# Gated attention on one core of Trainium2: tiles unrolled into a pipeline, scores per batch in strips of 64 rows

**Trace summary.** How to read it: one execution, slowest core, us unless ns; L and a number is a source line. 1 busy time by engine, 2 the same in 40 slices (tenths; PEclk the granted TensorE clock), 3 DMA queues, 4 the chain that set the end, 5 groups by cost and what they waited for, 6 DMA issues and landing times. The chain is left out here.

```text
span 2267.9 us, 37792 instructions
## 1 busy us (share of the span) xinstructions
PE 1880.4 (83%) x13580; PEld 1244.1 (55%) x13580; DVE 1278.8 (56%) x2477; ACT 914.4 (40%) x1506; POOL 579.1 (26%) x527
## 2 busy tenths in 40 slices
PE   4887887887477775699999999999999999994646
PEld 2554555555355553256749475674947658483434
DVE  7466654566045442487475766647486574752742
ACT  3553565554233331245252533526253252531222
POOL 6122331233033330042150604215060230500210
PEclk9999998999688897889899999989999899995766
DMA  3676454666300004111010201101020120102000
GB/s 123 154 173 153 135 151 112 166 149 183 94 14 7 7 5 168 38 62 60 20 61 29 79 29 50 58 19 61 29 79 29 39 69 17 61 0 62 13 15 21
DMA packets 92541, 158.34 MB, mean 70 GB/s; under 512 B 12177, under 2 KB 83740, under 8 KB 91677
## 3 DMA queue, kind: packets, MB, share of 16 engines
q1 hardware_dynamic: 59070, 104.18, 13.9%
q10 hardware_dynamic: 33376, 52.79, 10.7%
HBM read 133.91 MB, written 23.03 MB: 69 GB/s over the span
## 5 line engine op out<-in xcount | busy, mean ns | idle before, releaser
L1557 DVE TENSOR_TENSOR gqa_work<-gqa_big_ps,gqa_work 128x512 f32<-128x512 f32 x224 | 152.5, 690 | 135.0 <-PE gqa_big_ps L1423 118.8
L1436 PEld LDWEIGHTS gqa_pv_ps<-gqa_v,gqa_work 128*128 128x128 f32 (+1 forms) x1792 | 215.1, 191 | 9.0 <-issue 3.5
L1436 PE MATMUL gqa_pv_ps<-gqa_v,gqa_work 128*128 128x129 f32 (+1 forms) x1792 | 218.0, 275 | 0.0
L1423 PE MATMUL gqa_big_ps<-gqa_q,gqa_k 128*128 128x256 f32 (+1 forms) x896 | 213.0, 381 | 0.0
L1324 ACT ACTIVATE gqa_work<-gqa_work 128x1024 f32<-128x1024 f32 x112 | 118.4, 1057 | 227.3 <-DVE gqa_work L1557 227.3
L1387 PE MATMUL gqa_pv_ps<-gqa_weights_wv,gqa_weights_ctxT 128*128 128x512 f32 x416 | 205.8, 619 | 0.9 <-ACT gqa_v L1255 0.9
L1359 PE MATMUL gqa_big_ps<-gqa_weights_ctxT,gqa_weights_wk 128*128 128x416 f32 (+1 forms) x512 | 196.0, 526 | 8.1 <-DVE gqa_by_sin L1534 8.1
L1534 DVE SCALAR_TENSOR_TENSOR gqa_by_sin<-gqa_big_ps,gqa_norm_w,gqa_sin 64x416 f32<-64x416 f32 (+2 forms) x288 | 190.5, 662 | 6.7
L1193 POOL TENSOR_TENSOR gqa_q<-gqa_q,gqa_by_sin 128x512 f32<-128x512 f32 x16 | 20.3, 1271 | 628.3 <-DVE gqa_by_sin L1534 628.3
L1423 PEld LDWEIGHTS gqa_big_ps<-gqa_q,gqa_k 128*128 128x128 f32 (+1 forms) x896 | 155.2, 183 | 32.1 <-DVE gqa_work L1557 6.9
L1540 DVE TENSOR_REDUCE gqa_peaks<-gqa_big_ps 128x1 f32<-128x416 f32 (+1 forms) x256 | 134.1, 584 | 46.1 <-PE gqa_big_ps L1409 46.1
(11 more groups left out here) (391 smaller groups left out, 3392.1 us busy)
## 6 DMA issues: line engine op xcount, KB each, us to landing
cross_k_stack<-cross_k_spread ACTq DMA_DIRECT2D x32, 672.0 KB, 14.4
gqa_work<-gqa_rstd_rows SPq DMA_DIRECT2D x24, 832.0 KB, 4.9
cross_k_stack<-cross_k_spread ACTq DMA_DIRECT2D x32, 528.8 KB, 9.8
gqa_weights_ctxT<-in_ctxT SPq DMA_DIRECT2D x7, 1601.0 KB, 6.4
cross_k_spread<-cross_k_parts SPq DMA_DIRECT2D x24, 448.0 KB, 6.4
cross_k_spread<-cross_k_parts SPq DMA_DIRECT2D x24, 352.5 KB, 2.8
gqa_pos<-in_pos SPq DMA_DIRECT2D x10, 800.5 KB, 4.2
gqa_work<-gqa_rstd_rows SPq DMA_DIRECT2D x8, 834.0 KB, 4.1
```

The lines of the kernel that those rows point to most:

```text
L1423: mm = pe.matmul(bank[:, g % 2 * 256:g % 2 * 256 + 256], k_sb[:, g, lo:lo + n], q_sb[:, 4 * g:4 * g + 4, :], start=(g % 2 == 0), stop=(g % ...
L1436: mm = pe.matmul(pv_ps[:, i // 3, i % 3 * 129:i % 3 * 129 + 129], prob[0:n, j % SLOTS, i, :], v_sb[0:n, j, i // 2, :], start=(j == 0 and i ...
L1557: v.tensor_tensor(prob[0:n, j % SLOTS, 4 * half:4 * half + 4, :].rearrange("p i k -> p (i k)"), big_ps[0:n, 2 * (j % 2) + half, :], peak_r ...
```

**Old kernel.**

| | us |
|---|---|
| median of three executions (lowest to highest) | 2251.52 (2248.98 to 2262.75) |
| the profiled execution, its own time | 2269.47 |
| span of its trace | 2267.9 |
| gated attention, first TensorE work | at 615.89 |
| the four outputs `gated_y` computed | at 681.3, 743.0, 804.4, 865.9 |
| TensorE busy in the whole span | 1880.4 (83%) |

**Computes.**

```python
x = x + _L0_attn_ref(_layernorm(x, axis=-1), w_qkv, w_o, q_norm_w, q_norm_b, k_norm_w, k_norm_b)

# inside _L0_attn_ref: H, KV, D = 16, 4, 128
qkv = x @ w_qkv.T
qg, k, v = jnp.split(qkv, [2 * H * D, 2 * H * D + KV * D], axis=-1)
q, gate = jnp.split(qg, 2, axis=-1)
...
q = _layernorm(q, q_norm_w, q_norm_b)
k = _layernorm(k, k_norm_w, k_norm_b)
...
q = _rope(q, cos, sin)
k = _rope(k, cos, sin)
k = jnp.repeat(k, H // KV, axis=1)
v = jnp.repeat(v, H // KV, axis=1)
scores = jnp.einsum('bhqd,bhkd->bhqk', q, k) / math.sqrt(D)
causal = jnp.tril(jnp.ones((S, S), bool))
scores = jnp.where(causal[None, None], scores, -jnp.inf)
attn = jax.nn.softmax(scores, axis=-1)
out = jnp.einsum('bhqk,bhkd->bhqd', attn, v)
out = out.transpose(0, 2, 1, 3).reshape(B, S, H * D)
out = out * jax.nn.sigmoid(gate)
return out @ w_o.T
```

**Patch.** The loops over tiles are unrolled, and every engine's list is reordered: while the softmax of tile t runs, TensorE projects tile t+1 and its gates; the heads of tile t+1 are turned between the values and the output projection of tile t; the scores of tile t+1 come last. `v` and `gate` get two buffers by tile. Rotation is split into five units of four heads. Scores are taken per batch, on strips of 64 rows of the contraction and 64 columns of the result, so that the other batch is not computed, and the half-filled copy of the keys (`k_halves`) goes. `SelfSoftmax` is replaced by `PairSoftmax`, which the rotary attention of the program already uses; it works on half as many elements, in two halves of eight heads. Values are copied to both halves of the partitions, and each product with them contracts 64 rows.

```diff
-        k_halves = S.sb("k_halves", [P, 2, KV // 2, 2, P])
-        v_sb = S.sb("v", [P, KV * D])
-        gate = S.sb("gate", [P, H, P])
+        v_sb = S.sb("v", [P, 2, 2, KV * D])
+        gate = S.sb("gate", [P, 2, H, P])
...
-        soft = SelfSoftmax(S, score_ps, turn_ps, float(D) ** -0.5)
+        soft = PairSoftmax(S, score_ps, probT_ps, float(D) ** -0.5)
...
+                def rotate(t):
+                    wide = sin[:, :].unsqueeze(1).unsqueeze(1).broadcast_to([P, 2, 2, P])
+                    for n in range(UNITS):
+                        g.wait_ge(affine_done.sem, affine_done.at(t, n + 1))
+                        g.tensor_tensor(of_unit(by_sin, n), of_unit(turned, n), wide, ALU.mult).then_inc(sin_done.sem, 1)
+                        g.wait_ge(cos_done.sem, cos_done.at(t, n + 1))
+                        g.wait_ge(sin_done.sem, sin_done.at(t, n + 1))
+                        g.tensor_tensor(of_unit(rope, n)[:, 1, :, :], of_unit(by_cos, n)[:, 1, :, :], of_unit(by_sin, n)[:, 0, :, :],
+                                        ALU.add).then_inc(imag_done.sem, 1)
+                rotate(0)
+                for t in range(TILES):
                     soft.gpsimd(g, t)
+                    if t + 1 < TILES:
+                        rotate(t + 1)
...  (ScalarE, in the loop over t)
+                    if t + 1 < TILES:
+                        for n in range(2):
+                            copy_raw(t + 1, n)
+                    a.preload_act_table_set("natural_log_exp_and_others")
+                    soft.exponentials(a, t)
+                    if t + 1 < TILES:
+                        for n in range(2, UNITS):
+                            copy_raw(t + 1, n)
+                        copy_values(t + 1)
+                        head_power(t + 1)
+                    soft.copy_turned(a, t)
+                    if t + 2 < TILES:
+                        N.scalar(a, t + 2)
+                    if t + 1 < TILES:
+                        make_gates(t + 1)
+                        scale_heads(t + 1)
...  (TensorE)
+                def scores(t):
+                    pe.wait_ge(real_done.sem, real_done.at(t, UNITS))
+                    pe.wait_ge(imag_done.sem, imag_done.at(t, UNITS))
+                    for pair in range(H // 2):
+                        for part in range(2):
+                            for half in range(2):
+                                strip = slice(half * HALF, half * HALF + HALF)
+                                for batch in range(2):
+                                    cols = slice(batch * SEQ, batch * SEQ + SEQ)
+                                    mm = pe.matmul(score_ps[cols, half, pair * SEQ:pair * SEQ + SEQ], rope[strip, part, pair, cols],
+                                                   rope[strip, part, H // 2 + pair // 4, cols], start=(part == 0), stop=(part == 1),
+                                                   skip_group_check=True)
+                    mm.then_inc(soft.scores_done.sem, 2)
...
+                for t in range(TILES):
+                    if t + 1 < TILES:
+                        project(t + 1)
                     soft.tensor(pe, t, K.ident)
+                    if t + 1 < TILES:
+                        project_gates(t + 1)
+                    weigh(t)
+                    if t + 1 < TILES:
+                        turn_heads(t + 1)
+                    project_out(t)
+                    if t + 2 < TILES:
+                        turn_rows(t + 2)
+                    if t + 1 < TILES:
+                        scores(t + 1)
...  (VectorE, in the loop over t)
+                    soft.peaks(v, t)
+                    if t + 1 < TILES:
+                        for n in range(3):
+                            statistics(t + 1, n)
+                    soft.sums(v, t)
+                    if t + 1 < TILES:
+                        for n in range(3, UNITS):
+                            statistics(t + 1, n)
+                        moments(t + 1)
+                        if t + 2 < TILES:
+                            N.statistics(v, t + 2)
+                        normalise_heads(t + 1)
+                    apply_gates(t)
+                    if t + 2 < TILES:
+                        N.normalise(v, t + 2)
+                    if t + 1 < TILES:
+                        rotate(t + 1)
+                    finish(t)
+                    if t + 2 < TILES:
+                        copy_rows(t + 2)
```

More of the change, by code:

```diff
@@ L1588, in context_gqa @@
         S.clear()
[L1593 to L1674, removed]
@@ L1801, in _, with copy_raw @@
[L1801 to L1805, removed]
+                def copy_raw(t, n):
+                    a.wait_ge(projected.sem, projected.at(t, n + 1))
+                    a.copy(raw[:, n, :], proj_ps[:, n % 2, :]).then_inc(raw_done.sem, 1)
@@ L1806, in _, with copy_values, head_power @@
+                def copy_values(t):
+                    a.wait_ge(projected.sem, projected.at(t, UNITS + 1))
+                    for batch in range(2):
+                        for strip in range(2):
+                            a.copy(v_sb[strip * SEQ:strip * SEQ + SEQ, t % 2, batch, :],
+                                   proj_ps[batch * SEQ:batch * SEQ + SEQ, UNITS % 2, :]).then_inc(v_done.sem, 1)
+                def head_power(t):
                     a.wait_ge(head_mv_done.sem, head_mv_done.at(t))
@@ L1809, in _, with make_gates, scale_heads @@
                     a.activation(head_rstd[:, :], head_log[:, :], ACT.Exp, scale=-0.5).then_inc(head_rstd_done.sem, 1)
-                    a.wait_ge(projected.sem, projected.at(t, UNITS + 1))
-                    a.copy(v_sb[:, :], proj_ps[:, UNITS % 2, :]).then_inc(v_done.sem, 1)
+                def make_gates(t):
+                    for n in range(GATES):
+                        q = UNITS + 1 + n
+                        a.wait_ge(projected.sem, projected.at(t, q + 1))
+                        a.activation(gate[:, t % 2, 4 * n:4 * n + 4, :], proj_ps[:, q % 2, :].rearrange("p (h k) -> p h k", h=4),
+                                     ACT.Sigmoid).then_inc(gate_done.sem, 1)
+                def scale_heads(t):
                     for n in range(UNITS):
@@ L1821, in _ @@
                         last.then_inc(affine_done.sem, 1)
-                    for n in range(4):
-                        a.wait_ge(projected.sem, projected.at(t, UNITS + 2 + n))
-                        a.activation(gate[:, 4 * n:4 * n + 4, :], proj_ps[:, n % 2, :], ACT.Sigmoid).then_inc(gate_done.sem, 1)
-                    N.scalar(a, t + 1)
-                    soft.scalar(a, t)
+                a.preload_act_table_set("natural_log_exp_and_others")
+                a.wait_ge(N.eps_set.sem, N.eps_set.at(0))
@@ new lines, in _ @@
+                a.wait_ge(eps_set.sem, eps_set.at(0))
+                N.scalar(a, 0)
+                a.wait_ge(small_loaded.sem, small_loaded.at(0, 12))
+                for n in range(UNITS):
+                    copy_raw(0, n)
+                copy_values(0)
+                head_power(0)
+                N.scalar(a, 1)
+                make_gates(0)
+                scale_heads(0)
+                for t in range(TILES):
+                    if t + 1 < TILES:
+                        for n in range(2):
+                            copy_raw(t + 1, n)
+                    a.preload_act_table_set("natural_log_exp_and_others")
+                    soft.exponentials(a, t)
[10 more added lines that the diff above has]
+                        scale_heads(t + 1)
@@ L1828, in _, with consumed @@
             @block.tensor
             def _(pe):
-                pe.wait_ge(W.loaded.sem, W.loaded.at(0, 2))
-                N.tensor(pe, 0, K.ident)
-                with pe.Fori(0, TILES) as t:
-                    pe.wait_ge(N.xnT_done.sem, N.xnT_done.at(t))
-                    for n in range(UNITS + 1):
-                        if n >= 2:
-                            pe.wait_ge(raw_done.sem, raw_done.at(t, n - 1))
+                def consumed(t, q):
+                    if q < UNITS:
+                        pe.wait_ge(raw_done.sem, raw_done.at(t, q + 1))
+                    elif q == UNITS:
+                        pe.wait_ge(v_done.sem, v_done.at(t, 4))
+                    else:
+                        pe.wait_ge(gate_done.sem, gate_done.at(t, q - UNITS))
@@ L1837, in _, with project @@
+                def project(t):
+                    pe.wait_ge(N.xnT_done.sem, N.xnT_done.at(t))
+                    for q in range(UNITS + 1):
+                        if q >= 2:
+                            consumed(t, q - 2)
+                        elif q == 0 and t >= 2:
+                            pe.wait_ge(y_done.sem, y_done.at(t - 2))
                         for c in range(CH):
-                            w = wqk[:, c, n * 512:(n + 1) * 512] if n < UNITS else wv[:, c, :]
-                            mm = pe.matmul(proj_ps[:, n % 2, :], N.xnT[:, c, :], w, start=(c == 0), stop=(c == 1))
```

(131 more changed lines are left out.)

123 lines of the change are left out of this document (37 added, 86 removed).

**Effect.** The edit saved 2.4% of the run time.

The changed kernel takes 2203.76 us (median of four executions, 2201.97 to 2212.44); the kernel before, on the same chip, takes 2257.14 us. The ratio is 0.9761, with a 95% interval of 0.9734 to 0.9788: 2.4% faster, 53.4 us between the medians.

The account below looks back on a forecast made before the run. Gated attention was taken as bound by the order of work in each tile, then by TensorE's sum. 46 us to first scores, three periods of 43 and 22 at the end give 197, 53 less: 2198 us, range 2182 to 2217.

Parts of the forecast that it names:

- The total, 2198 us, 53 us less: Whole kernel: from 2251.5 to 2198 us, all from gated attention, 250 to 197 us; other stages untouched.
- A tile of 43 us: Gated attention, period per tile: about 40 us of TensorE work plus 3 us added, where a tile took 61.4.
- 3 us of waits: Each gated attention tile: 3 us added for the rotation, mostly covered by the output projection, and a short gate-table wait.
- the transposes of probabilities: Softmax of gated attention, on TensorE: half of these transposes go, about 1.5 us less a tile.
- 46 us until the first scores are done: Start of gated attention: projection, gates, turning, rotation and the second tile's norm take about 46 us.
- this second wait: First tile of gated attention: the second tile's norm delays the gates; counted within the 46 us.
- 22 us for the last softmax, values and output: End of gated attention: 22 us after the three periods for the last tile's softmax, values and output.
- A start at the same place: Gated attention stage: counted from 616 to 866, 250 us before, and forecast at 197 us after.
- What bounds the kernel: Gated attention tile: order of work bounds its 61.4 us, TensorE busy 46.3; with overlap TensorE's own sum becomes the bound.
- The weight given to the overlap: Gated attention tile: overlap against TensorE's idle 15 us; shorter products save 4.5 us in scores, about 1.5 in transposes.
- The other side: Scores: full weight loads make 128 products cost 21 us, not 9.24; about 2299 us in all; chance of slower 0.03.
- My own price of 4.7 us: Scores of a tile: 128 products of 64 x 64 take 4.7 us for 9.24, from 64 in 2.36 us in rotary attention.

**Why the prediction was right.**

The main cause, by the runs: of the 56.8 us that gated attention lost, the narrow scores, softmax and values (per batch, so that the other batch is neither multiplied nor sent through the softmax) hold the largest part. Alone, in the old order, they saved 27.5 us; taken out of the changed kernel they cost 31.9. The overlap of tiles saved 17.7 us, the division of the rotation 7.3 (10.3 when taken out of the changed kernel), and the early first norm 4.3. Put in one after the other, in the order norm, narrow, rotation, overlap, the four steps make up the whole: 4.3 + 27.5 + 7.3 + 17.7 = 56.8. These are stages of one trace for each kernel, and TensorE's clock alone differs between traces by up to some 5 us (an estimate from the run with the doubled softmax), so the two small parts are less sure than the two large ones. The whole executions agree on the large ones: by the ratios of their times the narrow parts alone are worth 26 us and the overlap 21, each with some 14 us to either side; they are too coarse to tell which of the two is larger, or to show the rotation's part.

**The total, 2198 us, 53 us less.** The medians lie 53.4 us apart, and gated attention lost 56.8 us in the traces (8.0 before TensorE's first work, 48.8 after it), so the size and the sign were right. That the two differences agree to 0.4 us is luck: the four executions before alone spread over 17 us, and the terms of the sum were not all right.

**A tile of 43 us.** From one tile to the next it took 43.9. I had put TensorE's work at 40 us and 3 us of waits beside it; the trace has 36.7 and 7.2. The scores took 3.7 us and not 4.7, the values, which I had left as they were, 2.1 and not 3.9, and the transposes of probabilities, of which I had struck out 1.5 us, fell by 2.4 (3.5 to 1.0). The waits are 3.8 us for the rotation, 1.5 to 2.0 for a bank of the gates and about 1.4 for scaled heads. Two misses cancelled, by luck.

**46 us until the first scores are done.** It took 51.3 us from TensorE's first work. This term was too small: the first rotation has no output projection to run beside, and TensorE waited 10.6 us for it; and the gates waited 7.0 us for a bank while ScalarE stood behind the norm of the second tile. I had named this second wait, but the term did not hold it all. TensorE's timeline after:

```profile
637.64 5.36 PE L1840 MATMUL gated_proj_ps<-gated_xnT,gated_wg 128*128 128x128 f32 x32 [7.00 <-ACT gated_gate L1762]
...
658.85 3.69 PE L1866 MATMUL gated_score_ps<-gated_rope 64*64 64x64 f32 x128 [10.63 <-POOL gated_rope L1726]
```

**22 us for the last softmax, values and output.** They took 18.5, to the start of the last output.

**A start at the same place.** The forecast counted both stages from TensorE's first work and gave 197 us; it took 201.2. What brought the total back is a step that I had missed in the diff: the first norm no longer waits for the tables, and TensorE starts 3.9 us after the first load, not 12.0. This too was luck. By itself, with the loops unrolled, that step was worth 4.3 us of the stage (257.6 for 261.9) and a ratio of 0.9963 in the time of the kernel; in the changed kernel it was not taken out alone.

**What bounds the kernel.** I said that the order of work in a tile bounds it, and that the overlap makes TensorE's own list the bound. The first half is confirmed: with the overlap taken away alone, TensorE waits 5.4 us for the softmax and 3.3 us for the norm of the heads in a tile, and a tile takes 54.1 us. The second half holds, but for the 7.2 us of waits that stay in a tile. With the wide scores, softmax and values put back in the changed kernel, a tile grows by 8.6 us: the products of the scores take 8.9 to 10.1 us for 3.7, those of the values 3.6 for 2.1. With the softmax of the other engines doubled, a tile does not grow (44.0 us), though a higher clock helped there by up to some 2 us a tile.

**The weight given to the overlap.** Of the 18.4 us a tile that I forecast, 12 were idle time saved and 6 were shorter products; the traces have some 8 and more than 9, so I had given the idle time too large a share. In the runs the overlap gave 10.2 us a tile, the narrow parts 6.4 in the old order, the division of the rotation 1.6. But there are only three periods among four tiles: the overlap gained 30.6 us in them and gave 12.9 back around them, 11.6 of these in a first tile whose scores come later. The narrow parts pay in the last tile too (6.1 us) and cost nothing in the first. That is why the larger step per tile is the smaller one in the sum; the prediction had the long first tile in its sum without saying that it is the price of the overlap.

**The other side: 128 small products that each pay a weight load of 0.18 us.** I had feared 21 us for them (which is 128 times 0.165 us, what 33 us for 200 loads gives; the 0.18 was too high), and it did not happen: in the changed kernel they took 3.69 us at a granted clock of 0.50. At a clock of 1.00, in the last tile of the kernel without overlap, they took 2.10 us:

```profile
807.02 2.10 PE L1852 MATMUL gated_score_ps<-gated_rope 64*64 64x64 f32 x128 [2.92 <-POOL gated_rope L1726]
```

That is 16 ns each, weight load included, while 64 products of 128 columns for the gates took 7.71 us in the kernel with the doubled softmax, also at 1.00: 120 ns each. In proportion to columns a product of 64 would take 60 ns. The products for the values, 64 rows by 128 columns on two halves of the array, lie between: 32 of them took 2.05 us in the changed kernel (686.49 to 688.54), 64 ns each. So the traces fit small products, and their weight loads, that ran beside each other on different quarters or halves of the array. The Trainium skill, "TensorEngine Tiling (Array Packing)", section "Key Properties", says that different tiles of the array can load weights and multiply in parallel. The trace agrees, with the 16 ns above. My own price of 4.7 us was too high as well: the 64 such products in the rotary attention, from which it came, took 37 ns each at a clock of 0.78.

Left open: how the part of the narrow form that is not softmax divides between the scores, the values, the transposes and the copies, since these were only put back together; and what the stage would take if the first tile's gates came after its heads, which was not tried.

**What to carry to other kernels.**

A pipeline over tiles pays for its periods and is charged for its first tile: with four tiles, 10.2 us a tile, 30.6 in three periods, became 17.7 us in all, so read the time to the first result as carefully as the period. Work that multiplies by zeros (two batches in one product, a mask that removes one) is worth removing before and after tiles overlap (27.5 and 31.9 us here). Once they overlap, most of a tile is TensorE's own list, and work beside it costs less: doubling the softmax added 5.7 us to the stage, up to 11 by the estimate at equal clock, and most of what was measured lay in the last tile, which has nothing to run beside. To learn what a bundled change owes to which part, take each part out alone, and compare the stage inside the traces where the rest of the program varies more than the parts.

**What the runs showed of the hardware.**

**A lower clock after a short wait, but not always.** The granted clock in the second half of the gates, for the three tiles that run in the periods of the changed kernel (windows; the number after the five engines is the clock, where 1.00 is 2.4 GHz and 0.50 is 1.2 GHz):

```profile
681.00:686.50 5.50, 5.41 (x34) 5.29 (x34) 1.94 (x8) 1.13 (x3) 0.00 (x0) 0.69 0.00 0
725.70:731.10 5.40, 5.36 (x32) 5.28 (x32) 1.88 (x8) 1.07 (x2) 0.00 (x0) 0.68 0.00 0
769.80:773.60 3.80, 3.79 (x34) 3.67 (x34) 2.28 (x9) 1.05 (x2) 0.00 (x0) 1.00 0.00 0
```

Ahead of the first two TensorE had waited 1.97 us, and the same 32 products took 5.47 us; ahead of the third it had waited 1.54 us, and they took 3.84. The lower clock cost 1.6 us in each of two tiles, nearly as much as the wait itself. The wait alone does not decide it. With the rotation in one piece, the same 32 products after the same wait of 1.97 us took 3.84 us in one tile and 5.47 in the next:

```profile
676.22 3.84 PE L1839 MATMUL gated_proj_ps<-gated_xnT,gated_wg 128*128 128x128 f32 x32 [1.97 <-ACT gated_gate L1761]
...
722.22 5.47 PE L1839 MATMUL gated_proj_ps<-gated_xnT,gated_wg 128*128 128x128 f32 x32 [1.97 <-ACT gated_gate L1761]
```

With the wide scores put back they took 3.84 us after 1.99 us in both tiles. With the softmax doubled the wait was elsewhere, and the mean clock was 0.96 or more in every tile. What decides the clock after such a wait stays open here; what it does to a comparison is plain, since 1.6 us a tile came and went with no change in the work.

**VectorE beside GpSimd.** The same product on VectorE takes 0.69 us and, a little later in the first tile of the changed kernel, 1.75 us (timeline of both engines):

```profile
645.65 0.69 DVE L1965 TENSOR_TENSOR gated_by_cos<-gated_turned,gated_cos 128x512 f32<-128x512 f32 x1 [0.99 <-ACT gated_turned L1771]
645.77 1.70 POOL L1723 TENSOR_TENSOR gated_by_sin<-gated_turned,gated_sin 128x512 f32<-128x512 f32 x1 [37.78 <-ACT gated_turned L1771]
...
648.55 1.44 POOL L1723 TENSOR_TENSOR gated_by_sin<-gated_turned,gated_sin 128x512 f32<-128x512 f32 x1
648.80 1.75 DVE L1965 TENSOR_TENSOR gated_by_cos<-gated_turned,gated_cos 128x512 f32<-128x512 f32 x1
```

Where VectorE starts first it is done in 0.69 us; where GpSimd's product already runs, it ends 0.56 us after that one. The Trainium skill, "GPSIMD Engine Reference", section "Specifications", says that GpSimd shares its interfaces to SBUF with VectorE, with contention when VectorE reads two inputs from there. The trace agrees. It costs little here, since GpSimd's own 1.44 + 0.99 us a unit set the rotation's pace of 2.5 us.
